# Expert matmuls grouped by kind, transposes two tiles ahead, and four bias additions moved into the attention stage

**Trace summary.** The page is one execution under the profiler, slowest core; times in us unless marked ns, Lnnn a source line. Parts: engine busy times, 40 slices in busy tenths (PEclk is TensorE's granted clock), DMA queues, the critical chain, the costliest instruction groups (busy, mean ns, idle before and its releaser), DMA issues.

```text
span 288.9 us, 7004 instructions
## 1 busy us (share of the span) xinstructions
PE 281.6 (97%) x2211; PEld 264.0 (91%) x2211; DVE 234.7 (81%) x704; ACT 203.5 (70%) x447; POOL 165.6 (57%) x171
## 2 busy tenths in 40 slices
PE   8999999999999999999999999999999999999994
PEld 8777777689999999999999999999999999999883
DVE  4999995775676849887989898888989898976694
ACT  3697788651223447899999999999998998886330
POOL 3357777777777503677655555555555555555830
PEclk9999999999999999999999999999999999999999
DMA  6925654115459340587787877788787887757898
GB/s 204 301 80 167 198 186 131 48 58 168 144 177 349 113 112 3 146 280 234 267 252 252 248 257 256 240 274 254 246 251 231 252 269 253 240 189 253 277 196 231
DMA packets 40628, 59.85 MB, mean 207 GB/s; under 512 B 5456, under 2 KB 24528, under 8 KB 40368
## 3 DMA queue, kind: packets, MB, share of 16 engines
q1 hardware_dynamic: 35072, 48.13, 54.7%
q0 software_dynamic: 5520, 11.28, 12.2%
HBM read 45.24 MB, written 15.17 MB: 209 GB/s over the span
## 4 chain that ended last, share of the span: by engine, by line
PE 91%; DVE 4%; ACT 1%; DMA 1%; issue 1%; POOL 0%; DVEq 0%; POOLq 0%
PE bank L1385 20%; PE bank L1160 13%; PE bank L1161 13%; PE bank L1162 13%; PE bank L1232 5%; PE bank L1304 4%; PE bank L1360 3%; PE bank L1338 3%; PE bank L1235 3%; PE bank L1315 2%; PE bank L1209 2%; PE bank L1188 2%; PE bank L1340 2%; PE bank L1210 2%; PE bank L1217 2%; PE bank L1329 2%
## 5 line engine op out<-in xcount | busy, mean ns | idle before, releaser
L415 POOL DMA_INDIRECT result<-h_sb,wide x86 | 85.7, 997 | 66.7 <-ACT h_sb L573 52.4
L1160 PE MATMUL bank<-parts_hi,xT_hi 128*128 128x256 f32 x258 | 83.0, 322 | 0.2 <-DVE parts_lo L1048 0.2
L1385 PE MATMUL bank<-down,wide 128*128 128x128 f32 x516 | 78.4, 275 | 0.0
L409 POOL DMA_INDIRECT slot_x<-wide,slot x64 | 62.7, 980 | 21.6 <-issue 19.2
L567 ACT ACTIVATE gate_sb<-bank,down 128x256 f32<-128x256 f32 x129 | 61.3, 475 | 19.2 <-PE bank L1162 18.1
L1162 PE MATMUL bank<-parts_hi,xT_lo 128*128 128x256 f32 x258 | 72.8, 282 | 0.0
L1161 PE MATMUL bank<-parts_lo,xT_hi 128*128 128x256 f32 x258 | 72.6, 281 | 0.0
L1385 PEld LDWEIGHTS bank<-down,wide 128*128 128x128 f32 x516 | 68.2, 191 | 0.3 <-DVE wide L1054 0.2
L1054 DVE SCALAR_TENSOR_TENSOR wide<-bank,down,gate_sb 128x256 f32<-128x256 f32 x129 | 61.5, 477 | 3.5 <-ACT gate_sb L567 1.8
L1160 PEld LDWEIGHTS bank<-parts_hi,xT_hi 128*128 128x128 f32 x258 | 49.2, 191 | 0.6 <-DVE parts_lo L1048 0.6
L1161 PEld LDWEIGHTS bank<-parts_lo,xT_hi 128*128 128x128 f32 x258 | 49.1, 190 | 0.0
(11 more groups left out here) (134 smaller groups left out, 482.1 us busy)
## 6 DMA issues: line engine op xcount, KB each, us to landing
up<-in_expert SPq DMA_DIRECT2D x43, 384.0 KB, 3.4
down<-in_expert SPq DMA_DIRECT2D x43, 259.0 KB, 4.1
wide<-slot_x SPq DMA_DIRECT2D x43, 132.0 KB, 3.2
out<-x_all SPq DMA_DIRECT2D x7, 256.0 KB, 5.5
slot_x<-in_pads SPq DMA_DIRECT2D x12, 132.0 KB
x_all<-in_x SPq DMA_DIRECT2D x3, 512.0 KB, 6.1
wide<-wide SPq DMA_DIRECT2D x3, 512.0 KB, 3.9
kT_all<-result SPq DMA_DIRECT2D x3, 512.0 KB, 5.1
```

Source lines behind the costliest of these rows:

```text
L409: nc.gpsimd.indirect_dma_start(slot_x, bass.IndirectOffsetOnAxis(ap=slot[:, k, t:t + 1], axis=0), wide[k][:, t, :], None).then_inc(pushed[ ...
L415: nc.gpsimd.indirect_dma_start(result, bass.IndirectOffsetOnAxis(ap=xs_sb[j % ROW_RING][:, s, D:D + 1].bitcast(u32), axis=0), ys_sb[:, j % ...
L1160: mm(dst, w_high, x_high, start=True, stop=False)
L1385: last = mm(bank[u][:, s * D:(s + 1) * D], eact[:, u, c, s * P:(s + 1) * P], e2_sb[j % WEIGHT_RING][:, W_DOWN + c * D:W_DOWN + (c + 1) * D ...
```

**Starting point.**

- time, median of 3 runs: 291.32 us (291.18 to 291.58)
- time of the profiled execution: 291.03 us
- its span: 288.9 us
- TensorE matmuls busy: 281.6 us (97%)
- VectorE / ScalarE / GpSimd busy: 234.7 / 203.5 / 165.6 us
- share of TensorE in the chain that ended last: 91%
- granted TensorE clock: full in the whole span
- 150 to 200 us: TensorE / VectorE / ScalarE busy: 50.00 / 44.01 / 45.59 us
- waits of TensorE's matmuls, 90 to 289 us: 0.2 us, one

**Computes.**

```python
xn = layernorm(x)
# attention
q, k, v = (gelu(xn @ W1 + b1) @ W2 + b2 for each of the three)
o = (tril(q @ k.T) / scale) @ v
attn = layernorm(o) * ln_w + ln_b
# feed-forward
geglu = lambda h: a * gelu(g)          # a, g = halves of h
ys = geglu(xn @ Ws1 + bs1) @ Ws2 + bs2             # shared expert, hidden 256
w  = softmax over the two best of (xn @ Wr + br) / 1.5
yr = sum_e w[e] * (geglu(xn @ We1[e] + be1[e]) @ We2[e] + be2[e])   # 12 experts, hidden 384
out = x + attn + ys + yr
```

**Patch.** TensorE does the 18 up matmuls of a tile in one run, then the transposes of the tile after next, then all down products of the tile before. ScalarE and VectorE split the rows of tile j + 2 at the end of tile j, and VectorE evacuates the results of tile j - 2 at the start of tile j. The additions of the constant row (ln_b + bs2) to x_all of batches 0 to 3 move out of the expert tiles into the attention loop, behind scores_diag of iterations 2 to 5. At the end, batch 0 moves from the plain loads to those whose second half is accumulated by DMA, and VectorE's additions are put in another order.

```diff
-BIAS_AT = {j + 2: b for j, b in SCALE_AT.items()}
+EARLY_BIAS = (0, 1, 2, 3)
+BIAS_AT = {j + 2: b for j, b in SCALE_AT.items() if b not in EARLY_BIAS}
...
-LOADS = (2, 3, 0)
-ADDING_LOADS = (4, 1, 5, 6, 7)
+LOADS = (2, 3)
+ADDING_LOADS = (0, 4, 1, 5, 6, 7)
...
 # scalar engine
             shared_gate(AHEAD, 0)
+            rows_high(1)
             for j in range(EXPERT_TILES):
                 if j + 1 < EXPERT_TILES:
                     weight_high(j + 1)
-                if j + 1 == EXPERT_TILES:
+                expert_gate(j, 0)
+                if j >= 2:
                     weigh_rows(j - 2)
-                expert_gate(j, 0)
-                if j + 1 < EXPERT_TILES:
-                    rows_high(j + 1)
-                    if j >= 2:
-                        weigh_rows(j - 2)
                 expert_gate(j, 1)
...
                 expert_gate(j, 2)
+                if j + 2 < EXPERT_TILES:
+                    rows_high(j + 2)
...
 # vector engine, attention loop
                     scores_diag(b + 2, PAIRS[(b + 2) % 3][0])
                     if b == 0:
                         begins()
+                    if b - 2 in EARLY_BIAS:
+                        add_bias(b - 2)
...
             shared_product(AHEAD, 0)
+            rows_low(1)
             for j in range(EXPERT_TILES):
+                if j >= 2:
+                    expert_rows(j - 2)
                 if j + 1 < EXPERT_TILES:
                     weight_low(j + 1)
-                expert_act(j, 0)
-                if j + 1 < EXPERT_TILES:
-                    rows_low(j + 1)
-                else:
-                    expert_rows(j - 1)
-                expert_act(j, 1)
-                if 0 < j < EXPERT_TILES - 1:
-                    expert_rows(j - 1)
-                expert_act(j, 2)
+                for c in range(CR):
+                    expert_act(j, c)
+                if j + 2 < EXPERT_TILES:
+                    rows_low(j + 2)
...
 # vector engine, end
+            shared_product(4, 1)
             add_choice(2, 0)
-            shared_product(4, 1)
+            shared_product(5, 0)
             add_choice(2, 1)
-            shared_product(5, 0)
-            add_choice(3, 0)
             shared_product(5, 1)
             add_shared(4)
+            add_choice(3, 0)
             add_choice(3, 1)
-            add_choice(0, 0)
             shared_product(6, 0)
-            add_choice(0, 1)
             shared_product(6, 1)
+            add_both(0)
             add_both(4)
             add_shared(5)
+            shared_product(7, 0)
             add_both(1)
-            shared_product(7, 0)
-            add_both(5)
             shared_product(7, 1)
             add_shared(6)
+            add_both(5)
             add_both(6)
             add_both(7)
             add_last(0)
...
 # tensor engine
             def slot_transposes(j):
                 pe.wait_ge(e_x[j % ROW_RING], 16 * (j // ROW_RING) + 16)
+                if j:
+                    pe.wait_ge(e_lo, rows_split(j - 1))
...
             shared_up(AHEAD, 0)
-            for j in range(EXPERT_TILES - 1):
+            slot_transposes(1)
+            for j in range(EXPERT_TILES):
                 for c in range(CR):
                     expert_up(j, c)
-                    if c == 0:
-                        slot_transposes(j + 1)
-                    if j:
+                if j + 2 < EXPERT_TILES:
+                    slot_transposes(j + 2)
+                if j:
+                    for c in range(CR):
                         expert_down(j - 1, c)
-            j = EXPERT_TILES - 1
-            expert_up(j, 0)
-            for c in range(CR):
-                expert_down(j - 1, c)
-            expert_up(j, 1)
-            expert_up(j, 2)
             for c in range(CR):
-                expert_down(j, c)
+                expert_down(EXPERT_TILES - 1, c)
```

More of the change, by code:

```diff
@@ L78 @@
 ADD_AT = {j + 1: b for j, b in SCALE_AT.items()}
-BIAS_AT = {j + 2: b for j, b in SCALE_AT.items()}
+EARLY_BIAS = (0, 1, 2, 3)
+BIAS_AT = {j + 2: b for j, b in SCALE_AT.items() if b not in EARLY_BIAS}
 EARLIER = AHEAD + 2 * BATCH
-SUMMED = {2: EARLIER + 2, 3: EARLIER + 5, 0: EARLIER + 7, 4: EARLIER + 8, 1: EARLIER + 10, 5: EARLIER + 11, 6: EARLIER + 13}
-HALF_SUMMED = (EARLIER + 15, EARLIER + 16)
-DOWN_FREE = {6: EARLIER + 4, 7: EARLIER + 9}
-LOADS = (2, 3, 0)
-ADDING_LOADS = (4, 1, 5, 6, 7)
+SUMMED = {2: EARLIER + 2, 3: EARLIER + 5, 0: EARLIER + 6, 4: EARLIER + 7, 1: EARLIER + 9, 5: EARLIER + 11, 6: EARLIER + 12}
+HALF_SUMMED = (EARLIER + 14, EARLIER + 15)
+DOWN_FREE = {6: EARLIER + 3, 7: EARLIER + 8}
+LOADS = (2, 3)
+ADDING_LOADS = (0, 4, 1, 5, 6, 7)
 STORES = (2, 3, 0, 4, 1, 5, 6)
@@ L285, in rows_landed, with rows_split @@
             return 16 * SUB * (j // ROW_RING + 1)
+        def rows_split(j):
+            return 2 + j if j < 2 else 2 * j + 1
         def evacuated(m):
@@ L1111, in _ @@
                     add_bias(BIAS_AT[j])
+            expert_rows(EXPERT_TILES - 2)
             expert_rows(EXPERT_TILES - 1)
@@ L1296, in shared_down @@
                     pe.wait_ge(x_add, b - 1)
-                elif b < AHEAD + 1:
-                    pe.wait_ge(x_add, b)
+                elif b == AHEAD - 1:
+                    pe.wait_ge(x_add, AHEAD - 1)
+                elif b == AHEAD:
+                    pe.wait_ge(x_add, AHEAD + len(EARLY_BIAS))
                 elif b > AHEAD + 1:
```

**After the run.** The edit cost 0.99% of the run time.

| | before | changed |
|---|---|---|
| time, median of 4 runs each | 291.45 us (291.18 to 292.16) | 294.61 us (294.04 to 294.85) |
| ratio of the times | | 1.0099, 95% interval 1.0078 to 1.0121 |
| span of the profiled execution | 288.9 us | 292.8 us |
| VectorE / ScalarE busy | 234.7 / 203.5 us | 235.9 / 195.5 us |
| share of TensorE in the chain that ended last | 91% | 83% |

What follows compares the result with a forecast made beforehand. The prediction took TensorE to bound the kernel. Attention +2.2 us, two removed waits -0.4 each, the end +0.6 and regrouping 0 made +2.0, so 293.3 us, range 291.2 to 294.6, slower 0.79.

Steps and rivals of the forecast that it cites:

- the attention term: Attention loop: moved bias additions delay states_out and attend, 0.6 us each before batches 3, 4, 5, about 0.4 before 6; +2.2 us.
- the term for the end: Kernel end: three combined additions instead of two after add_shared(6) cost +0.6 us; a sixth accumulating load may land late, unpriced.
- Grouping the up and the down matmuls wins nothing by itself: Expert tiles: changing from down to up costs TensorE nothing visible; 42 regrouped tiles give 0, plus or minus 0.5 us.
- A hidden cost of some 0.07 us for each return to up matmuls, worth 6 us: Expert tiles: two returns vanish in 42 tiles, time about 287.5 us; faster by over 0.2% was given 0.13.
- Two small waits go, at the start and the end of the expert tiles, for -0.8 us together: Expert tiles: rows split earlier remove a start-up wait, -0.4 us; the last down run's wait for its last product goes, -0.4.

**Why the prediction came out as it did.**

The forecast was 293.3 us, in a range of 291.2 to 294.6; the changed kernel took 294.61 us where the kernel before took 291.45. The direction was right and the attention term fitted, but the term for the end was about a third of what it turned out to be, so the time lies at the very upper edge of the range, and only its width takes it in.

The main cause of the measured outcome is the place of the four bias additions: behind scores_diag and in front of states_out, where attend waits for the state. They cost 2.2 us of the 3.16. The shift is in the traces: the first transpose of the expert tiles starts at 105.97 us before and at 108.16 us after. With nothing but these four additions moved ahead of scores_diag, into 1.21 us of VectorE's idle time, it starts at 106.02 us, and the kernel took 292.45 us, 2.16 us less than the changed one. The rest of the loss, some 1.3 us by the medians, is at the end of the kernel.

- *Grouping the up and the down matmuls wins nothing by itself.* It held. The prediction compared the step within a run (0.111 us) with a block of four followed by an up matmul (0.56 us) and found no cost of changing over. After the change a tile lasts 3.71 us and not 3.70; with the regrouping alone the kernel took 291.13 us against 291.55 in the same comparison, ratio 0.9983 (0.9967 to 0.9999), and a tile 3.71 us.
- *A hidden cost of some 0.07 us for each return to up matmuls, worth 6 us* was the way to the other side. It is refuted by the same numbers: the first up matmul behind down products is drawn with 0.36 us before and after, but it starts about 0.08 us early, so the two cancel. A duration of a pipelined matmul is no price; the distance between starts is. The Trainium skill, TensorE: Matmul & The Clock Gate, Part 2, says that the drain of one matmul overlaps the fill of the next, so that the gap between them is shorter than the latency of one; the traces agree, with 0.12 us from start to start where one of 256 columns is drawn with 0.28.
- *Three iterations lose 0.6 us each and the fourth 0.4.* It held: attend follows attend after 4.14 us in place of 3.54, and the sum of the four was 2.19 us against the 2.2 forecast.
- *Two small waits go, at the start and the end of the expert tiles, for -0.8 us together.* Roughly: the expert tiles won 0.48 us in the profiled executions, 0.49 with the regrouping alone, with some 0.01 us more for each of about 40 tiles set against it.
- *The end costs +0.6 us, for one more combined addition behind the shared sum of batch 6, and a sixth accumulating load may land late, at no price.* This is the step that failed. The end cost 1.76 us in the profiled execution up to the last additions, and with loads and order of the end put back the kernel took 293.34 us, 1.27 us less. The addition itself was priced a little too high: with three of them and no wait in front, the way from the shared sum of batch 6 to the last additions took 2.60 us against 2.18 with two, 0.42 us more. What was put at nothing was the wait for the loads. VectorE waited 1.98 us for the accumulated load of batch 4 and 0.90 us for that of batch 7, where the kernel before had waited 0.16 us for one of batch 5. The first of these pushed the shared sum of batch 6 back by only 0.26 us; the second made the way behind that sum 3.68 us and not 2.60. So the 1.76 us are 0.26 + 0.42 + 1.08.
- *Is the late load due to the sixth load, or to the order?* Not settled; both can do it. In the changed kernel the fifth load landed 16.8 us after the first shared matmul, about as the last of five elsewhere (16.1 to 16.7), and the sixth, batch 7's, 1.6 us behind it at 18.36. That speaks for the sixth load. But with batch 0 loaded plainly again and the new order kept, the last of the five came at 17.9 us, VectorE still waited 0.81 us for it, and the kernel took 294.68 us, as slow as the changed one. With the later part of the order put back on top of that, it took 293.28 us and waited for no load. So taking away the sixth load alone did not help, and five loads with the later order old are as good as the whole end put back; six loads with the old order were not run.

What stays open is also why the order of additions makes the same five loads land later. The stores leave when a batch is summed, and they share the DMA engines with these loads: the engines show a share of 1.1 in the last stretches of every kernel here. That late batches push stores into the time of the last loads fits, but it is argued only. With five loads the late landing was there when both parts of the order were new (10.7 us from issue at most); with the later additions back in the old order it was 9.6 us (293.28 us), with batch 2 alone added early again 9.5 us (293.85 us, a difference to 294.68 that is within the intervals). Each is one execution, and executions differ: the kernel with the four additions moved ahead of scores_diag, which has the end of the changed one, waited 1.28 and 0.48 us for these loads, and its last additions started 0.8 us earlier, counted from the first shared matmul. Adding up the medians, 2.2 for the place of the biases, 1.3 for the end and -0.4 for the regrouping make 3.1 of the 3.16 us.

**What to carry to other kernels.**

Before an operation is moved into a stage with idle time, look at which side of the wait the idle time lies: an addition of 0.6 us was free ahead of scores_diag and cost all of its length behind it. Judge pipelined matmuls by the distance of their starts over a whole period, as durations suggest prices that are not there. At the end of a kernel, where loads, sums and stores share the DMA engines and one engine takes the sums in order, a new order of the sums has to be priced with the landing of each load, and not only by the additions in front of the last store. The length of a wait is no price either: 1.98 us in the middle of the sums cost 0.26 us, and 0.90 us in front of the last one cost all of it and more.

**What the hardware showed beyond that.**

Two kinds of matmul, split ones of 256 columns and plain float32 ones of 128, can alternate every 0.4 to 0.8 us on TensorE at no measurable cost: 3.70 us for a tile with six changes, 3.71 with two.

An accumulating load of 256 KB needed from 4.2 to 10.7 us from issue to landing, the first of a queue the least and the last the most. In the changed kernel the fifth and the sixth were issued 0.5 us apart and landed 1.6 us apart. The Trainium skill, in DMA: Bandwidth & Descriptors, Anatomy of one DMA — SWDGE (gpsimd) path, fits a transfer issued by GpSimd with about 2.0 us and its bytes at 436 GB/s, an estimate of 2.6 us for this size; the measurements here are of loads in a queue behind each other and beside stores, and they decide for this place. The same page says, in SWDGE vs HWDGE vs iDMA, that a DMA engine takes its queues in turn, those issued by GpSimd and those issued by the other engines; that stores delay such loads would fit it, and no run here shows it by itself.
